# Edge passes of a four-layer GNN kernel: edges on 128 partitions, one addition per step, step weights in PSUM

## The diff under test

1. `EP` is 128 rather than 125 and `EC` 1,664 rather than 1,700. The last partition holds 1,172 edges; the remaining 492 columns of it are padding, which is scattered behind the table's end. Batches have 26 columns: 64 batches, 42 beside the count pass and 22 beside the second product. Loads and stores of the records are split by partitions (112, 15 and 1).
2. Every block now has at least one tile, so the 8 tiles of a step lie in at most 8 neighbouring blocks. TensorE loads for each tile a register with the PSUM offset of its block relative to the first tile's, clears the step's PSUM sums by a matmul of zeros (bf16; two of them where 8 sums don't fit in one bank), and accumulates each tile into its block's region. VectorE loads one offset and adds the 8 regions in one instruction. The offsets are made beside the sort.
3. The 8 weights per edge row of a step, with which the gathered rows are multiplied, are written to PSUM rather than SBUF (in the second typed pass by a copy on ScalarE, in attention by ScalarE's exponential).

```diff
-EP = 125
-EC = E // EP
+EP = P
+EC = 1664
+EL = E - (EP - 1) * EC
+EPAD = EC - EL
-SC = 25
+SC = 26
...
+def load_regions(nc, row, g, aw):
+    _, values = nc.values_load_multi_w_load_instructions(
+        row[:, bass.ds(g * G, G)], engines=[ENG.PE], min_val=0, max_val=(G - 1) * aw + (SPLIT if aw > D else 0), ...
+    return values
...
-        numbers = c["iota"][:, :] if kind == "attention" else ps("numbers", [P, 512])[:, 0:P]
+        if kind == "attention":
+            numbers = c["iota"][:, :]
+        else:
+            held = ps("held", [P, 512])
+            numbers, weights = held[:, 0:P], [held[:, P:P + G]]
+            if kind == "typed_again":
+                weights = [ps(f"weights{s}", [P, 512])[:, 0:G] for s in range(2)]
...
+                def stage_weights(s):
+                    wait_positive(act, weighed, s.g - 1)
+                    nc.scalar.copy(weights[s.slot], field(3, s.g)).then_inc(placed, 1)
...
-                        nc.scalar.activation(small[:, 2, :], small[:, 1, :], ACT.Exp).then_inc(expd, 1)
+                        nc.scalar.activation(found[:, :, G:G + G // 2], small[:, 1, :].rearrange("p (h j) -> p h j", h=2), ACT.Exp).then_inc(expd, 1)
...
                 def sum_up(s):
+                    regions = load_regions(nc, region_row, s.g, aw)
                     pe.wait_ge(masked, s.g + 1)
                     if weighs:
                         pe.wait_ge(weighed, (s.g + 1) * KW)
...
-                    wait_positive(pe, added, (s.g - 1) * G)
+                    wait_positive(pe, added, s.g - 1)
+                    for k in range(banks):
+                        pe.matmul(sums[s.slot][:, k * 512:k * 512 + per * aw], zeros[:, 0:P], zeros[:, 0:per * aw],
+                                  start=True, stop=False, skip_group_check=True)
                     for j in range(G):
...
-                        mm = pe.matmul(sum_ap(s.slot, j), mask[s.slot][:, j, :], what,
-                                       start=(j % per == 0), stop=(j % per == per - 1), skip_group_check=True)
+                        mm = pe.matmul(sums[s.slot][:, bass.ds(regions[j], aw)], mask[s.slot][:, j, :], what,
+                                       start=False, stop=(j == G - 1), skip_group_check=True)
...
-                        dve.tensor_tensor(m[:, :, :], r[:, :, 0:D], small[:, 7, :].unsqueeze(2).broadcast_to([P, G, D]),
+                        dve.tensor_tensor(m[:, :, :], r[:, :, 0:D], weights[0].unsqueeze(2).broadcast_to([P, G, D]),
...
                 def add_sums(s):
-                    offsets = load_blocks(nc, ENG.DVE, acc_row, s.g)
+                    first, = load_blocks(nc, ENG.DVE, acc_row, s.g, n=1)
                     dve.wait_ge(summed, s.g + 1)
-                    for j in range(G):
-                        wait_positive(dve, added, s.g * G + j)
-                        to = acc[:, bass.ds(offsets[j], aw)]
-                        dve.tensor_tensor(to, to, sum_ap(s.slot, j), ALU.add).then_inc(added, 1)
+                    wait_positive(dve, added, s.g)
+                    to = acc[:, bass.ds(first, G * WIDE)].rearrange("p (h j w) -> p h j w", h=banks, w=WIDE)[:, :, :, 0:aw]
+                    of = sums[s.slot][:, :].rearrange("p (h x) -> p h x", h=banks)[:, :, 0:per * aw].rearrange(
+                        "p h (j w) -> p h j w", w=aw)
+                    dve.tensor_tensor(to, to, of, ALU.add).then_inc(added, 1)
...
                 for to, of in ((s_i, src), (d_i, dst), (t_i, etype), (w1, ew), (w2, ew2)):
-                    sp.dma_start(to[:, :], of.rearrange("(p c) -> p c", c=EC)).then_inc(loaded, 16)
+                    for a, b in ((0, 112), (112, last)):
+                        sp.dma_start(to[a:b, :], of[a * EC:b * EC].rearrange("(p c) -> p c", c=EC)).then_inc(loaded, 16)
+                    sp.dma_start(to[last:EP, 0:EL], of[last * EC:E].rearrange("(a c) -> a c", a=1)).then_inc(loaded, 16)
```

## The computation

```python
h = relu(layernorm(x))                          # L0: relational, two rounds
  msg = h[src];  seg = dst * 65 + edge_type
  agg = segment_sum(msg, seg) / max(count(seg), 1);  conv = einsum('nrd,rdk->nk', agg, W_r) + h @ W_root + b
  h   = relu(conv) + relu(h @ res_W + res_b)
x += h;  h = relu(layernorm(x))                 # L1: cosine weights, summed by src
  sim = dot(Wh[row], Wh[col]) / (|Wh[row]| |Wh[col]|)
  x  += scale * (c0 * segsum(base * relu(sim) * Wh[col], row) + c1 * segsum(base * -relu(-sim) * Wh[col], row) + c2 * Wh)
h = relu(layernorm(x))                          # L2: attention, summed by src
  e = exp(leaky_relu(s_src[src] + s_dst[dst], 0.2))
  x += elu(segsum(e * h[dst], src) / segsum(e, src))
h = relu(layernorm(x))                          # L3: two propagations with 1/sqrt(deg) on both ends, then a linear layer
```

## Baseline

| what | before |
|---|---|
| median of 3 runs | 18601.43 us (18599.33 to 18615.4) |
| profiled execution, its own time / its span | 18611.24 us / 18609.4 us |
| busy: PE, DVE, ACT, POOL | 9655.5, 8013.3, 2081.6, 12768.7 us |
| mean granted TensorE clock | 0.551 of 2.4 GHz |
| first scatters (beside the count pass) | 1385 to 2942 us |
| first typed pass, first gather to last addition | 3000 to 5296 us |
| second scatters (beside the second product, whose copies end near 6102 us) | 5377 to 6347 us |
| second typed pass, first gather to last weighing | 6364 to 8591 us |
| cosine pass, first gather to last addition | 8804 to 11214 us |
| attention pass, first gather to last weighing | 11317 to 13894 us |
| propagation passes, first to last gather | 13998 to 18495 us |

### Profiler output for the unedited kernel

The page is one execution under the profiler, slowest core; times in us unless marked ns, Lnnn a source line. Parts: engine busy times, 40 slices in busy tenths (PEclk is TensorE's granted clock), DMA queues, the critical chain, the costliest instruction groups (busy, mean ns, idle before and its releaser), DMA issues. The chain is left out here.

```text
span 18609.4 us, 200091 instructions
## 1 busy us (share of the span) xinstructions
PE 9655.5 (52%) x45592; PEld 8526.7 (46%) x45593; DVE 8013.3 (43%) x19346; ACT 2081.6 (11%) x4380; POOL 12768.7 (69%) x12625
## 2 busy tenths in 40 slices
PE   0471104888868233333787875777763333333333
PEld 0231104877743133332777775777763333333333
DVE  6997714555530133334555554333333222322222
ACT  0350000111136000000111111111110000000000
POOL 0577776777767777774767665666656777677775
PEclk9795555555579555555555555555555555555555
DMA  1470001111159211112111122111122111211111
GB/s 45 179 284 2 2 2 15 25 25 25 25 157 300 54 26 26 26 26 42 26 26 26 26 25 26 24 24 24 24 20 33 28 28 28 32 28 28 28 28 28
DMA packets 788971, 856.81 MB, mean 46 GB/s; under 512 B 330764, under 2 KB 618188, under 8 KB 788669
## 3 DMA queue, kind: packets, MB, share of 16 engines
q0 software_dynamic: 393440, 370.17, 13.0%
q1 hardware_dynamic: 395482, 486.09, 8.0%
HBM read 395.97 MB, written 457.57 MB: 46 GB/s over the span
## 5 line engine op out<-in xcount | busy, mean ns | idle before, releaser
L238 POOL DMA_INDIRECT prop_rows<-node_table,prop_index x3520 | 3321.7, 944 | 1294.5 <-issue 1113.0
L238 POOL DMA_INDIRECT typed_rows<-typed_table,typed_index x3520 | 3384.9, 962 | 1199.5 <-issue 1119.5
L326 PE MATMUL prop_sums<-prop_rows,prop_mask 128*128 128x64 f32 x7040 | 1614.9, 424 | 2990.1 <-DMA prop_rows<-node_table,prop_index 2959.8
L326 PEld LDWEIGHTS prop_sums<-prop_rows,prop_mask 128*128 128x128 f32 x7040 | 1534.6, 330 | 3070.4 <-issue 3070.4
L326 PE MATMUL typed_sums<-typed_msg,typed_mask 128*128 128x64 f32 x7040 | 1591.7, 419 | 2063.3 <-DVE typed_msg L382 1673.3
L326 PEld LDWEIGHTS typed_sums<-typed_msg,typed_mask 128*128 128x128 f32 x7040 | 1511.7, 326 | 2190.2 <-issue 2190.2
L1171 POOL DMA_INDIRECT order_b<-move_b_what,move_b_at x1700 | 2009.2, 1182 | 672.8 <-issue 517.0
L238 POOL DMA_INDIRECT attention_rows<-node_table,attention_index x1760 | 1766.5, 1004 | 920.8 <-issue 447.5
L238 POOL DMA_INDIRECT cosine_rows<-node_table,cosine_index x1760 | 1674.7, 952 | 930.4 <-issue 502.2
L352 DVE TENSOR_TENSOR prop_mask<-rec_a,prop_numbers 128x1024 f32<-128x1024 f32 x440 | 537.3, 1222 | 2729.7 <-PE prop_sums L326 2729.6
L326 PE MATMUL attention_sums<-attention_msg,attention_mask 128*128 128x65 f32 x3520 | 807.4, 421 | 639.5 <-DVE attention_msg L423 629.1
(11 more groups left out here) (280 smaller groups left out, 14494.8 us busy)
## 6 DMA issues: line engine op xcount, KB each, us to landing
typed_table<-y_buf SPq DMA_DIRECT2D x442, 448.0 KB, 3.9
typed_table<-spare SPq DMA_DIRECT2D x440, 448.0 KB, 3.0
typed_rows<-typed_table,typed_index POOLq DMA_INDIRECT x3520, 2.4
prop_rows<-node_table,prop_index POOLq DMA_INDIRECT x3520, 2.5
cosine_rows<-node_table,cosine_index POOLq DMA_INDIRECT x1760
attention_rows<-node_table,attention_index POOLq DMA_INDIRECT x1760, 2.5
order_b<-move_b_what,move_b_at POOLq DMA_INDIRECT x1700, 2.5
node_table<-tab SPq DMA_DIRECT2D x8, 1666.0 KB, 18.1
```

The lines of the kernel that those rows point to most:

```text
L238: pool.indirect_dma_start(rows[s.slot][:, j, :], None, table, bass.IndirectOffsetOnAxis(ap=index[s.slot][:, j:j + 1], axis=0),).then_inc(g ...
L326: mm = pe.matmul(sum_ap(s.slot, j), mask[s.slot][:, j, :], what, start=(j % per == 0), stop=(j % per == per - 1), skip_group_check=True)
```

## Measured

Change in run time: -3.1%.

| what | before | after |
|---|---|---|
| median | 18603.65 us (4 runs, 18599.33 to 18615.4) | 18030.46 us (4 runs, 18026.23 to 18040.32) |
| ratio, 95% interval | | 0.9692 (0.9678 to 0.9705), 573 us less |
| span of the profiled execution | 18609.4 us | 18038.5 us |
| busy: PE, DVE, ACT, POOL | 9655.5, 8013.3, 2081.6, 12768.7 us | 9880.0, 6313.0, 2092.7, 12402.6 us |
| mean granted TensorE clock | 0.551 | 0.549 |

The account below looks back on a forecast made before the run. GpSimd's gather issue paces edge passes, TensorE-VectorE loops or collisions the slower ones, scatters two stages. Savings of 440 (scatters), 20 (sorting), 85 (typed), 155 (attention), less 110 (cosine), make 590 us: 18010 us, range 17880 to 18380.

Parts of the forecast that it names:

- The two stages that scatters bound: Count pass and second product: 1,092 scatters beside the first save 200 us, 572 beside the second save 240 us.
- the sorting: Sorting stage: shorter rows save 20 us.
- the propagations: Propagation passes, 440 steps: already run at the pace of GpSimd's gather issue, so nothing is taken from them.
- gathers keep their duration: Passes over the edges: 8 gathers of 0.944 us with about 0.31 us between them make 10.0 us a step.
- the odd number of partitions, not the direction of the transfer: GpSimd's scatters: 125 partitions cause the 1.18 us; if direction does, only 36 scatters are saved, about 55 us.
- the clearing: TensorE's clearing matmul, behind the wait for the weights: 0.5 us a step, costing cosine 110 us.
- the collision: Typed passes: gathers beside a VectorE all-SBUF multiplication take 1.45 us, not 0.94; avoiding it saves 70 and 15 us.
- The strongest way to a slower kernel: Scatters stay slow, TensorE's eight register loads are exposed, costing 395 us in cosine and first typed pass: 18905 us; slower 0.05.

## Looking back

### Why the prediction was right

Forecast were 18010 us, 17880 to 18380; measured 18030.46 us, 0.9692 of the time before. The two stages that scatters bound gave back 398 us, attention 221 and the first typed pass and the sorting 54; cosine, the second typed pass and the propagations cost 102 more. The mechanisms were right but for one, that gathers keep their duration; that the sum came within about 20 us is in part luck. Scatters, sorting, the typed passes and the propagations fell short of the forecast by 142 us together, attention and cosine came out 123 us better.

- **Main cause: a scatter of 128 partitions costs GpSimd 0.97 us, one of 125 1.18 us.** The forecast was that the odd number of partitions, not the direction of the transfer, makes the scatters dearer than the gathers, and that two stages, which GpSimd's scatters bound, would give back 440 us. They gave back 398 (165 and 233). With only the scatters set back to 125 partitions the mean was 1.182 us again, exactly that of before, the two stages took 345 us longer (227 and 118), and the kernel took 0.9862 of the time before instead of 0.9692. The remaining 53 us of the 398 belong to the 36 scatters fewer; the first stage has 42 more of them than before and the second 78 fewer, so half of the second stage's gain comes from the smaller number. With 128 partitions alone the kernel took 0.9827, so this part is worth 1.7 of the 3.1%. 112 partitions took 0.935 us and 124 took 1.323: what counts is how the number divides, not how large it is, nor that it is odd. By the DMA packets in the traces the records of a scatter go in 16 equal packets with 112 and 128 partitions, in 5 with 125 and in 4 with 124. The size was a little off because a scatter was put at the 0.944 us of a gather and takes 0.97, 26 us over 1,092 of them.

- **Attention: right in mechanism, too small.** The multiplication by the weights stood behind eight additions of 2.71 us; with one of 0.70 us it waits for the exponential. With eight additions put back alone, a step took 11.70 us again instead of 10.69. Forecast were 0.7 us a step (1.2 gained less 0.5 for clearing PSUM), measured 1.0: the clearing was the mis-sized term. In the mean of the pass, from the end of the look-up to the multiplication are 2.65 us where 3.88 were, 1.2 gained as forecast, and from the multiplication's end to the end of the next look-up, where the clearing lies, 7.33 us where 7.11 were, 0.22 lost. VectorE now waits for gathered rows at 164 of the 220 steps where it starts on looked-up values (438.1 us of its idle time), but in nearly all of them that costs nothing: at 211 of 218 steps the exponential follows ScalarE's copies of the turned masks and not VectorE's work on the values. At the other 7 the rows come too late, and these steps take 12.8 us in the mean. Gathers that were 0.011 us shorter, with the scatters set back to 125 partitions, left the step at 10.69 us, so they do not set it.

- **Cosine: the clearing was overpriced by half.** It was put at 0.5 us, near the 0.62 us that 520 columns of bf16 take. It does take 0.61 us, but the weight load of the first real matmul starts 0.07 us into it and the sums 0.40 us after its start: from the clearing to the next look-up are 3.71 us where 3.46 were before. The pass lost 53 us rather than 110. With eight additions and no clearing its step is 10.92 us, with one addition and the clearing 11.14. The 53 us hold only for the changed kernel's gathers: with the scatters alone set back to 125 partitions the gathers were 0.011 us shorter and the pass lost 107 us. Its step was 0.24 us longer, about 0.2 of it in two of VectorE's 8-column operations, which took 0.32 and 0.22 us in the mean instead of 0.17 beside gathers.

- **The typed passes: the collision is gone, but the gathers got slower.** A gather that starts beside a VectorE multiplication with both inputs in SBUF took 1.45 us. With the weights in PSUM no typed gather takes over 0.99 us, and with the weights put back into SBUF alone up to 1.48. In attention 193 gathers still take 1.45 us in the mean, beside the comparison that makes the masks, whose inputs both lie in SBUF there. The Trainium skill, "SBUF — State Buffer", section "Who interferes with whom", has a VectorE instruction with two SBUF inputs contend with a GpSimd instruction that reads SBUF, and one with at most one SBUF input, outside VectorE's two-port modes, not; the trace agrees, 1.45 against 0.95 us. Forecast were 85 us for both passes (70 and 15), measured 30 (46 saved, 16 lost): the step that failed is the assumption that a gather stays at 0.944 us. It takes 0.955 us in the changed kernel, 8 x 0.011 = 0.09 us a step, in all passes that gathers bound. The propagations, in which nothing else changed for GpSimd, got 33 us slower for it. With the scatters set back to 125 partitions, and nothing else, the gathers were at 0.943 us, the first typed pass at 10.10 instead of 10.18 us a step, and the two stretches 63 and 2 us shorter than before. So the 15 us of the second pass were not there to save: before, one of its 1,760 gathers took over 1.05 us, in the first pass 129.

- **Register loads on TensorE: hidden, as forecast.** The strongest way to a slower kernel was that the eight loads ahead of the sums are exposed. In cosine the clearing starts 0.06 us behind the weighing that releases it, where the sums started 0.13 us behind it before, so nothing of them is on the path.

- **Why 1,700 us less of VectorE's work saved so little.** In the count pass the single addition shows most: the pass ends at 1900 us instead of 2402. But GpSimd's scatters beside it end at 2767, so nothing of that counts. In the two typed passes and the propagations the gathers set the step: with eight additions put back the typed steps stay at 10.18 and 10.20 us and the propagations within 5 us. The second part alone is worth 1.1% (0.9718 with the weights in SBUF against 0.9827 with eight additions as well), which is attention's gain less what cosine pays.

The parts add up: 1.7% for the partitions, 1.1% for the single addition, 0.3% for weights in PSUM (with eight additions and 128 partitions 0.9827 without them and 0.9799 with them; 18316.1 and 18263.99 us), together 3.1%. What stays open is why gathers depend on the scatter's number of partitions: they do so even for the 14 gathers ahead of the first scatter (0.956 us before, 0.963 after, 0.955 with 125 again), so it isn't a state that the scatters of the same execution leave behind.

### What to carry to other kernels

Where GpSimd's issue of indirect DMAs sets the pace, look at the mean duration of each kind of DMA beside its number of partitions, and at how that number divides: 125 instead of 128 cost 22% here, and the padded layout needed 36 scatters fewer. Taking work off an engine pays only in the stage where that work stands ahead of what the next engine waits for; here that was one pass of seven. A matmul put ahead of others in a queue can cost less than its duration; here it was 0.25 of 0.61 us, since the next weight load ran under it.

### What the runs showed of the hardware that was not expected

- GpSimd's time for an indirect DMA of 16-byte records: 0.935 us with 112 partitions, 0.97 with 128, 1.18 with 125, 1.32 with 124. The records of one such DMA went in 16, 16, 5 and 4 packets.
- The duration of every gather depends on the scatters that the same program holds: 0.944 us in the median beside scatters of 125 partitions, 0.947 with 112 and 124, 0.955 to 0.958 with 128. The cause is open.
- VectorE's 8-column operations in cosine vary between 0.16 and 0.47 us from step to step. The one that took 0.36 us at 177 of 220 steps with scatters of 125 partitions, and at 12 in the changed kernel, was slow in both runs wherever it started 0.55 to 0.73 us after the start of a gather; in the changed kernel 84 of them start 0.50 to 0.54 us after one and take 0.16 us. With the same instructions a cosine step took 11.38 us there and 11.14 in the changed kernel. Why the steps fall into another rhythm beside gathers that are 0.011 us shorter is not shown.
